# Gram products of two samples in column halves, with larger units, twelve look-ups and a turned last layer

## The chip, the cores and the metric

One core of one Trainium2 chip. The metric is the device time of one execution in microseconds; before the change it is 117.89 us, the median of three runs (117.34 to 118.39). Engines: TensorE (PE; PEld are its weight loads), VectorE (DVE), ScalarE (ACT), GpSimd (POOL), SyncE (SP); 16 DMA engines serve all queues.

## The reference

A recommendation tower. 512 samples each look up one row in each of 27 tables (row length 128); all pairwise dot products of a sample's 27 rows (351 of them) together with 16 dense features go through three layers. All is fp32.

```python
e = jnp.stack([tbl_0[ids[:, 0]], ..., tbl_26[ids[:, 26]]], axis=1)   # (512, 27, 128)
dot = jnp.einsum('bnd,bmd->bnm', e, e)
z = dot.reshape(512, 27 * 27)[:, [i * 27 + j for j in range(1, 27) for i in range(j)]]
h = jnp.concatenate([z, dense_ctx], axis=1)                          # (512, 367)
h = jnp.maximum(h @ W_top1 + b_top1, 0.0)                            # (512, 512)
h = jnp.maximum(h @ W_top2 + b_top2, 0.0)                            # (512, 256)
y = h @ W_top3                                                       # (512, 1)
```

## The kernel before

The 512 samples are four tiles of 128. The work has two stages, and each engine runs its own list of instructions; semaphores tie the lists together.

**Stage 1, rows.** Sixteen tables are gathered: GpSimd issues one indirect DMA for each tile and table (L376, 64 of them, tile by tile, in four groups of four tables), and TensorE transposes a group's four blocks (`transposes`, L382) into `tr_ps`, from where VectorE (even groups) or ScalarE (odd groups) copies them into `embT` (L546), which holds each sample's vectors as columns. The other eleven tables have 1000 or 1250 rows and are looked up on TensorE instead (`look_up`, L402): SP loads the whole table (L316, L317) as 8 or 10 chunks of 125 rows, ScalarE rounds it to a high half `hi` (L659), VectorE subtracts for the low half `lo` (L588) and makes one-hot rows of the ids for all chunks but one (L582), ScalarE the last one (L666, L669). TensorE multiplies all chunks of `hi` (L417), then all of `lo` (L423), by the one-hots of all 512 samples; ScalarE copies the sum into `embT` (L637, `vectors`). The ids themselves are spread over the partitions by a product (`spread_ids`, L399), two tables ahead. `lo_ready` is counted once for a table (twice for each of the first two), and `AT_LOOKUP` (L219) puts six of the 16 groups of transposes between look-ups. Ahead of all this stand three warm-up products of zeros (L504).

After its last look-up VectorE clears two slots of `pairs` and the unused columns of `embT` (L595 to L597); the first Gram product waits for that.

**Stage 2, products and layers.** `STEPS` (L224 to L237) is one list that TensorE, VectorE and ScalarE all follow. A *unit* is 8 groups of 4 samples: for each group `gram` (L446) loads 122 columns of `embT` (four samples) as weights and streams 104 (the same samples' features 1 to 26), so that the wanted products lie in four blocks on the diagonal. Units go round two buffers in `gram_ps`, with a third of each tile in `acc` or, for the last tile, `tr_ps`. From a unit VectorE copies the blocks of samples 0 and 1 of the groups, ScalarE those of 2 and 3 (`move_pairs`, L539), eight copies each, into `pairs`. When all four units of a tile are copied, SP moves rows of `pairs` into free partitions by four small DMAs (L346), and loads the dense features of the tile after next once they have landed (L325); the next tile's moves also wait for those. Then come the layers: `h1` (L461; its slot that needs no moved rows first), relu on ScalarE and VectorE (L694, L614), `h2` (L485), relu (L699, L619), `y` (L496: 128 columns of `h2T` as weights, the one column of W3 streamed). In `STEPS` the layer h1 of a tile follows the Gram products of the next tile.

Of the kernel before, what the change touches and what calls it, by code (L numbers as in the profile page):

```python
# [36 lines left out]
LOOKED_UP_TABLES = [4, 6, 3, 7, 8, 5, 11, 12, 15, 20, 21]  # L37
# [39 lines left out]
def build_tower(nc, ids, ids_looked_up, dense_ctx_t, tables, W1, b1, W2, b2, W3, out):  # L77
# [39 lines left out]
    WARM = 3  # L117
# [5 lines left out]
    UNITG = 8  # L123
    UNITS = P // (SG * UNITG)
    WIDTH = SG * (FEATS - 1)
    ROWS = QUAD * (SG - 1) + FEATS - 1

    with ExitStack() as ctx:
# [28 lines left out]
        h2T = sb("h2T", [P, 2, H2C, P])  # L157
        y_sb = sb("y_sb", [P, TILES])
# [8 lines left out]
        gram_ps = pb("gram_ps", [P, 2, UNITG, P])  # L167
# [51 lines left out]
        AT_LOOKUP = {2: ORDER[0], 3: ORDER[1], 5: ORDER[2], 7: ORDER[3], 8: ORDER[4], 9: ORDER[5]}  # L219

        def tr(t, groups):
            return [("transposes", t, g) for g in groups if (t, g) in ORDER[len(AT_LOOKUP):]]

        STEPS = tr(1, [2]) + [("gram", 0, 0)] + tr(1, [3]) + [("gram", 0, n) for n in range(1, UNITS)]  # L224
        for t in range(1, TILES - 1):
            STEPS += [("gram", t, 0)] + [("y", t - 2, None)] * (t >= 2) + [("gram", t, 1)] + tr(t + 1, [0])
            STEPS += [("gram", t, 2)] + tr(t + 1, [1]) + [("gram", t, 3), ("h1", t - 1, None)]
            if t + 1 < TILES - 1:
                STEPS += tr(t + 1, [2, 3]) + [("h2", t - 1, None)]
            else:  # L230
                STEPS += tr(t + 1, [2]) + [("h2", t - 1, None)] + tr(t + 1, [3]) + [("y", t - 1, None)]
        t = TILES - 1
        STEPS += [("gram", t, u) for u in range(UNITS)]


        STEPS += [("h1", t - 1, None), ("h1 unmoved slot", t, None), ("h2", t - 1, None), ("h1", t, None),
                  ("y", t - 1, None), ("h2", t, None), ("y", t, None)]  # L237
# [9 lines left out]

        def one_hot(k, c):

            return onehot[0:ROWS_K, k % 2, batch * c:batch * (c + 1)]  # L250

        def spread_ps(k):

            return gram_ps[:, k % 2, 0:4, :].rearrange("p u c -> p (u c)")[:, 0:batch]
# [13 lines left out]
        SPARE = 2  # L268
        Y_AT = 3 * P + WIDTH

        def unit_buffer(t, n):

            if n == SPARE:
                return 2 if t < LAST else 3
            return (t + (0, 1, None, 0)[n]) % 2

        def unit_ps(t, n):

            if n == SPARE:
                return (acc[:, :, :].rearrange("p b (g c) -> p (b g) c", c=P) if t < LAST  # L280
                        else tr_ps[:, :, :, :].rearrange("p b g c -> p (b g) c"))
            return gram_ps[:, unit_buffer(t, n), :, :]

        def copied_units(t, n):

            for u in reversed(range(UNITS * t + n)):
                if unit_buffer(u // UNITS, u % UNITS) == unit_buffer(t, n):
                    return u + 1
            return 0

        def h1_ps(t, n):
            return acc[:, n // 2, P * (n % 2):P * (n % 2 + 1)] if t < LAST else gram_ps[:, n // 2, 4 * (n % 2), :]
# [14 lines left out]
        def _(sp):  # L307
            def load_table(k):
                f, r = LOOKED_UP[k], k % RING
                if k >= RING:  # L310

                    sp.wait_ge(lo_ready, parts_to(k - RING + 1))
# [42 lines left out]
            sp.wait_ge(stored, 16)  # L355
# [25 lines left out]
        def _(pe):  # L381
# [20 lines left out]
            def look_up(k):  # L402
# [16 lines left out]
                for c in range(CHS[k]):  # L419
                    for n, part in enumerate(parts(k)):  # L420
                        if c == part.start:
                            pe.wait_ge(lo_ready, parts_to(k) + n + 1)
# [4 lines left out]
            def gram(t, n):  # L427
# [4 lines left out]
                if t == 0 and n == SPARE:  # L432
# [11 lines left out]
                for g in range(UNITG):  # L444
                    p0 = SG * (UNITG * n + g)
                    last = nc.tensor.matmul(unit_ps(t, n)[0:ROWS, g, 0:WIDTH], vectors[:, QUAD * p0:QUAD * p0 + ROWS],  # L446
                                            embT[:, t, p0:p0 + SG, 1:FEATS], start=True, stop=True)
                last.then_inc(gram_done, 1)

            def h1(t, slots):  # L450

                copied = UNITS * (t + 1) + (SPARE + 1 if t < LAST - 1 else 0)
                pe.wait_ge(pairs_by_dve, copied)
                pe.wait_ge(pairs_by_act, copied)
                pe.wait_ge(w1_loaded, 16)
                for n in range(H1C):
# [10 lines left out]
            def h2(t):  # L467
# [8 lines left out]
                if t == LAST - 1:  # L476

                    pe.wait_ge(pairs_by_dve, UNITS * LAST + SPARE + 1)
                    pe.wait_ge(pairs_by_act, UNITS * LAST + SPARE + 1)
# [9 lines left out]
            def y(t):  # L489
                if t == LAST - 1:  # L490

                    pe.wait_ge(relu1_by_act, 2 * TILES)
# [5 lines left out]
                last.then_inc(y_done, 1)  # L498

            pe.wait_ge(blank_ready, 1)
            for _ in range(WARM):
                nc.tensor.matmul(tr_ps[:, 1, 0, :], blank[:, :], blank[:, :], start=True, stop=True)  # L504
# [5 lines left out]
            spread_ids(1)  # L510
            for k in range(NK):
# [5 lines left out]
            for kind, t, arg in STEPS:  # L517
# [10 lines left out]
                elif kind == "y":  # L528
                    y(t)

        def move_pairs(copy, t, n, s):
# [19 lines left out]
        def _(dve):  # L551
# [20 lines left out]
            for k in range(NK):  # L572
# [11 lines left out]
                for n, c in enumerate(parts(k)):  # L584
# [5 lines left out]
                    last.then_inc(lo_ready, 1)  # L590
# [7 lines left out]
            for kind, t, arg in STEPS:  # L598
# [17 lines left out]
                elif kind == "h2":  # L616

                    dve.wait_ge(h2_done, 2 * t + 2)
                    nc.vector.tensor_scalar(h2T[:, t % 2, 1, :], h2_ps(t, 1), b2_sb[:, 1:2], 0.0,  # L619
                                            ALU.add, ALU.max).then_inc(relu2_by_dve, 1)  # L620

            dve.wait_ge(y_done, TILES)
            nc.vector.tensor_copy(y_sb[:, LAST - 1:TILES], gram_ps[:, 0, 0, LAST - 1:TILES]).then_inc(y_copied, 1)

        @block.scalar
        def _(act):
# [51 lines left out]
            for kind, t, arg in STEPS:  # L678
# [10 lines left out]
                elif kind == "h1":  # L689

                    act.wait_ge(weights_loaded, 16 * 4)
                    for n in (0, 1):
                        act.wait_ge(h1_done, h1_read(t, n))
                        nc.scalar.activation(h1T[:, t % 2, n, :], h1_ps(t, n), ACT.Relu,  # L694
                                             bias=b1_sb[:, n:n + 1]).then_inc(relu1_by_act, 1)
                elif kind == "h2":

                    act.wait_ge(h2_done, 2 * t + 1)
                    nc.scalar.activation(h2T[:, t % 2, 0, :], h2_ps(t, 0), ACT.Relu,  # L699
                                         bias=b2_sb[:, 0:1]).then_inc(relu2_by_act, 1)  # L700

            act.wait_ge(y_done, LAST - 1)
            nc.scalar.copy(y_sb[:, 0:LAST - 1], acc[:, 0, Y_AT:Y_AT + LAST - 1]).then_inc(y_copied, 1)
# [39 lines left out]
```

## Time and profile before

| | |
|---|---|
| median of three runs | 117.89 us |
| lowest, highest | 117.34, 118.39 us |
| profiled execution: span from first to last instruction | 115.4 us |
| its own time beside the span | not given by the page |
| TensorE busy | 108.6 us, 94% |
| VectorE, ScalarE, GpSimd busy | 83.7, 76.4, 67.8 us |
| granted TensorE clock, mean | 0.999 |
| HBM read | 11.77 MB |

The profile is of one execution. Matmuls are pipelined and their ends are modelled, so the spacing of instructions says more than their busy time. The chain of waits is followed back from the last instruction, at each step to what released it. "Idle before" is what an engine waited just ahead of a group, with what ended most of it.

### The profile page before, as it was taken

To read this page: it belongs to the slowest core of one execution; us is meant where nothing else is said; L and a number is where in the kernel's file an instruction comes from. 1 tells how busy PE (TensorE), PEld (TensorE's weight loads), DVE (VectorE), ACT (ScalarE), POOL (GpSimd) and SP (SyncE) were. 2 spreads that over 40 slices of the span, in tenths; PEclk is the share of its full clock that TensorE was granted. 3 is DMA by queue.
4 is the path that set the end of the run, shared out by engine and by line. 5 is a ranking of instruction groups with operands and counts; after the bars stand their busy time and mean duration, and the time that the engine had idled before them with its cause. 6 is when DMAs were issued, how large, how long until landed. Compare 5 with 4: busy or idle time off the path is not lost.

```text
span 115.4 us, 2207 instructions
## 1 busy us (share of the span) xinstructions
PE 108.6 (94%) x729; PEld 96.9 (84%) x729; DVE 83.7 (73%) x287; ACT 76.4 (66%) x208; POOL 67.8 (59%) x72
## 2 busy tenths in 40 slices
PE   5599999999989999999799999999999989999991
PEld 4377886888768888887699899999999989999891
DVE  4699699996999996998858989542895416962121
ACT  5456997789958989984369977822778127971210
POOL 2777777777777777787777777776776000000000
PEclk9999999999999999999999999999999999999999
DMA  2898774886548769930221222221221100001000
GB/s 62 252 290 214 165 204 83 230 216 155 129 124 173 196 162 298 351 101 23 77 45 45 71 62 58 64 71 50 60 60 45 40 9 3 0 0 21 0 6 1
DMA packets 5661, 12.16 MB, mean 105 GB/s; under 512 B 2251, under 2 KB 2987, under 8 KB 5522
## 3 DMA queue, kind: packets, MB, share of 16 engines
q1 hardware_dynamic: 3580, 7.80, 25.0%
q0 software_dynamic: 2048, 4.20, 14.5%
q8 instruction: 6, 0.10, 0.4%
q14 instruction: 5, 0.04, 0.1%
q10 hardware_dynamic: 22, 0.02, 0.1%
HBM read 11.77 MB, written 0.00 MB: 102 GB/s over the span
## 4 chain that ended last, share of the span: by engine, by line
PE 70%; DVE 13%; DMA 6%; ACT 5%; issue 2%; SPq 2%
PE gram_ps L446 15%; PE acc L423 14%; PE acc L461 10%; PE acc L417 10%; DMA table<-in_tbl 6%; DVE onehot L582 5%; PE tr_ps L390 5%; PE acc L485 5%; DVE pairs L539 4%; PE gram_ps L461 3%; PE acc L446 3%; DVE lo L588 3%; ACT embT L637 2%; PE tr_ps L485 2%; PE tr_ps L446 1%
## 5 line engine op out<-in xcount | busy, mean ns | idle before, releaser
L376 POOL DMA_INDIRECT emb<-in_tbl,ids_sb x64 | 67.0, 1047 | 20.5 <-issue 19.2
L582 DVE TENSOR_SCALAR onehot<-idrel 125x512 fp32r<-125x512 f32 x81 | 29.1, 429 | 2.9 <-ACT idrel L651 2.8
L417 PE MATMUL acc<-onehot,hi 125*128 125x512 f32 x92 | 25.1, 419 | 1.0 <-DVE onehot L582 1.0
L539 DVE COPY pairs<-gram_ps 26x48 f32<-26x48 f32 (+1 forms) x96 | 19.5, 204 | 8.4 <-PE gram_ps L446 7.1
L539 ACT COPY pairs<-gram_ps 26x48 f32<-26x48 f32 (+1 forms) x96 | 18.7, 194 | 8.5 <-PE gram_ps L446 7.4
L423 PE MATMUL acc<-onehot,lo 125*128 125x512 f32 x92 | 23.4, 397 | 0.6 <-DVE lo L588 0.6
L446 PE MATMUL gram_ps<-embT 128*122 128x104 f32 x192 | 22.3, 270 | 1.2 <-ACT embT L637 0.7
L446 PEld LDWEIGHTS gram_ps<-embT 128*122 128x122 f32 x192 | 21.3, 187 | 1.7 <-ACT embT L637 0.9
L417 PEld LDWEIGHTS acc<-onehot,hi 125*128 125x128 f32 x92 | 17.7, 199 | 5.4 <-ACT hi L659 2.1
L423 PEld LDWEIGHTS acc<-onehot,lo 125*128 125x128 f32 x92 | 17.4, 191 | 5.4 <-DVE lo L588 1.8
L637 ACT COPY embT<-acc 128x512 f32<-128x512 f32 (+2 forms) x12 | 12.3, 1041 | 6.8 <-PE acc L423 6.8
L588 DVE TENSOR_TENSOR lo<-table,hi 125x256 fp32r<-125x256 f32 x46 | 16.3, 412 | 0.0
L659 ACT CAST hi<-table 125x1024 fp32r<-125x1024 f32 (+2 forms) x13 | 12.3, 949 | 3.7 <-DMA table<-in_tbl 3.7
L461 PE MATMUL acc<-pairs,w_sb 128*128 128x128 f32 x96 | 11.4, 277 | 0.0
L461 PEld LDWEIGHTS acc<-pairs,w_sb 128*128 128x128 f32 x96 | 10.9, 192 | 0.2
L390 PE MATMUL tr_ps<-ident,emb 128*128 128x128 f32 x64 | 9.4, 272 | 0.0
L390 PEld LDWEIGHTS tr_ps<-ident,emb 128*128 128x128 f32 x64 | 7.7, 142 | 0.9
L666 ACT ACTIVATE near<-idrel,chunk 125x512 f32<-125x512 f32 x11 | 8.0, 730 | 0.0
L669 ACT ACTIVATE onehot<-near 125x512 fp32r<-125x512 f32 x11 | 7.0, 633 | 0.3
L546 ACT COPY embT<-tr_ps 128x512 f32<-128x512 f32 x8 | 4.9, 610 | 3.0 <-PE tr_ps L390 2.9
L651 ACT ACTIVATE idrel<-gram_ps,base_f 125x512 f32<-125x512 f32 x10 | 6.8, 682 | 0.0
L614 DVE TENSOR_SCALAR h1T<-acc,b_sb 128x128 f32<-128x128 f32 x6 | 1.8, 347 | 5.9 <-PE acc L461 5.9
(51 smaller groups left out, 84.2 us busy)
## 6 DMA issues: line engine op xcount, KB each, us to landing
table<-in_tbl SPq DMA_DIRECT2D x8, 480.0 KB
table<-in_tbl SPq DMA_DIRECT2D x2, 600.0 KB
emb<-in_tbl,ids_sb POOLq DMA_INDIRECT x64, 3.5
w_sb<-in_W SPq DMA_DIRECT2D x1, 1024.0 KB
w_sb<-in_W SPq DMA_DIRECT2D x1, 512.0 KB, 8.9
table<-in_tbl SPq DMA_DIRECT2D x2, 240.0 KB
pairs<-pairs SPq DMA_DIRECT2D x16, 15.0 KB
table<-in_tbl SPq DMA_DIRECT2D x8, 20.0 KB
```

The costliest lines, as they stand in the source:

```text
L376: pool.indirect_dma_start(emb[:, t % EMB_RING, gathered_features.index(f), :], None, tables[f], bass.IndirectOffsetOnAxis(ids_sb[:, t, f:f ...
L390: last = nc.tensor.transpose(tr_ps[:, n % 2, k, :], emb[:, t % EMB_RING, first + k, :], ident[:, :])
L417: nc.tensor.matmul(acc[:, b, 0:batch], hi[0:ROWS_K, b, c, :], one_hot(k, c), start=(c == 0), stop=False)
L423: last = nc.tensor.matmul(acc[:, b, 0:batch], lo[0:ROWS_K, b, c, :], one_hot(k, c), start=False, stop=(c == CHS[k] - 1))
L446: last = nc.tensor.matmul(unit_ps(t, n)[0:ROWS, g, 0:WIDTH], vectors[:, QUAD * p0:QUAD * p0 + ROWS], embT[:, t, p0:p0 + SG, 1:FEATS], star ...
L461: last = nc.tensor.matmul(h1_ps(t, n), w1_sb[:, a, P * n:P * (n + 1)], pairs[:, t % 2, a + MOVED_SLOTS, :], start=(a == UNMOVED), stop=(a ...
L485: last = nc.tensor.matmul(h2_ps(t, m), w2_sb[:, c, P * m:P * (m + 1)], h1T[:, t % 2, c, :], start=(c == 0), stop=(c == H1C - 1))
L539: last = copy(pairs[QUAD * q:QUAD * q + FEATS - 1, t % 2, a:SLOTS, c0:c0 + UNITG], src.rearrange("r g a -> r a g"))
L582: nc.vector.tensor_scalar(one_hot(k, c), idrel[0:ROWS_K, b, 0:batch], float(c), None, ALU.is_equal).then_inc(onehot_by_dve, 1)
L588: last = nc.vector.tensor_tensor(lo[0:ROWS_K, b, two, :], table[0:ROWS_K, r, two, :], hi[0:ROWS_K, b, two, :], ALU.subtract)
L637: nc.scalar.copy(embT[:, tiles, :, LOOKED_UP[k]], src[:, tiles, :]).then_inc(vectors_out, 1)
L659: nc.scalar.copy(hi[0:ROWS_K, b, c, :], table[0:ROWS_K, r, c, :]).then_inc(hi_ready, 1)
```

## The change

- **Gram products in halves.** A group of four samples becomes two products of two samples: 58 columns of weights and 52 streamed columns each, written to PSUM partitions 0 to 57 and 64 to 121. The four blocks then take 52 columns, not 104, so a unit becomes 16 groups in the same PSUM space, a tile has two units, and each copy moves 16 groups. All units go round the two buffers of `gram_ps`.
- **`STEPS` is written out.** h1 of tile 0 now follows the Gram products of tile 1 and one group of transposes; h1 of tile 1 comes ahead of the Gram products of tile 2, h1 of tile 2 ahead of those of tile 3. h1 of tiles 1 and 2 also waits for the second relu of the tile before.
- **Twelve look-ups.** Table 9 (1250 rows, 10 chunks) is looked up and no longer gathered, and eight groups of transposes, all of tiles 0 and 1, lie between look-ups.
- **`lo_ready`** is counted for every two chunks.
- **The last layer** is turned round: W3's column is the weight, 128 columns of `h2T` are streamed; tiles 0 to 2 go in one batch and are stored ahead, tile 3 by itself. Samples are dealt to tiles in order, so that a tile's outputs are one row.
- **Warm-up**: four products ahead instead of three, and three more behind the first two spreads of ids.

```diff
-LOOKED_UP_TABLES = [4, 6, 3, 7, 8, 5, 11, 12, 15, 20, 21]
+LOOKED_UP_TABLES = [4, 6, 3, 7, 8, 5, 11, 12, 9, 15, 20, 21]
...
-    WARM = 3
+    WARM = 4
+    WARM_AGAIN = 3
...
-    UNITG = 8
+    HALF = SG // 2
+    UNITG = 16
     UNITS = P // (SG * UNITG)
-    WIDTH = SG * (FEATS - 1)
-    ROWS = QUAD * (SG - 1) + FEATS - 1
+    WIDTH = HALF * (FEATS - 1)
+    ROWS = QUAD * (HALF - 1) + FEATS - 1
...
-        h2T = sb("h2T", [P, 2, H2C, P])
-        y_sb = sb("y_sb", [P, TILES])
+        h2T = sb("h2T", [P, TILES, H2C, P])
+        y_sb = sb("y_sb", [P, 2, P])
...
-        gram_ps = pb("gram_ps", [P, 2, UNITG, P])
+        gram_ps = pb("gram_ps", [P, 2, UNITG, P // 2])
...
-        AT_LOOKUP = {2: ORDER[0], 3: ORDER[1], 5: ORDER[2], 7: ORDER[3], 8: ORDER[4], 9: ORDER[5]}
...
+        AT_LOOKUP = {2: ORDER[0], 3: ORDER[1], 5: ORDER[2], 6: ORDER[3], 7: ORDER[4], 8: ORDER[5], 10: ORDER[6],
+                     11: ORDER[7]}
+        STEPS = [("gram", 0, 0), ("gram", 0, 1), ("transposes", 2, 0), ("gram", 1, 0), ("gram", 1, 1),
+                 ("transposes", 2, 1), ("h1", 0, None), ("transposes", 2, 2), ("h2", 0, None), ("transposes", 2, 3),
+                 ("h1", 1, None), ("gram", 2, 0), ("transposes", 3, 0), ("gram", 2, 1), ("h2", 1, None),
+                 ("transposes", 3, 1), ("transposes", 3, 2), ("h1", 2, None), ("transposes", 3, 3),
+                 ("gram", 3, 0), ("gram", 3, 1), ("h2", 2, None), ("h1 unmoved slot", 3, None), ("y", 2, None),
+                 ("h1", 3, None), ("h2", 3, None), ("y", 3, None)]
...
+        def pieces_to(k):
+            return sum(CHS[:k]) // 2
...
         def unit_ps(t, n):
...
+            return gram_ps[:, n, :, :]
         def copied_units(t, n):
...
+            return max(UNITS * (t - 1) + n + 1, 0)
...
         def y_ps(t):
-            return acc[:, 0, Y_AT + t:Y_AT + t + 1] if t < LAST - 1 else gram_ps[:, 0, 0, t:t + 1]
+            return tr_ps[QUAD * t:QUAD * t + 1, 0, 1, :] if t < LAST else tr_ps[0:1, 1, 1, :]
...
+            rows = out.rearrange("(t p) o -> t (p o)", t=TILES)
+            sp.wait_ge(y_copied, 1)
+            sp.dma_start(rows[0:LAST, :], y_sb[0:QUAD * (LAST - 1) + 1:QUAD, 0, :]).then_inc(stored, 16)
             sp.wait_ge(y_copied, 2)
-            sp.dma_start(out.rearrange("(p t) o -> p (t o)", t=TILES), y_sb[:, :]).then_inc(stored, 16)
+            sp.dma_start(rows[LAST:TILES, :], y_sb[0:1, 1, :]).then_inc(stored, 16)
...
+                    if c % 2 == 0:
+                        pe.wait_ge(lo_ready, pieces_to(k) + c // 2 + 1)
...
                 for g in range(UNITG):
-                    p0 = SG * (UNITG * n + g)
-                    last = nc.tensor.matmul(unit_ps(t, n)[0:ROWS, g, 0:WIDTH], vectors[:, QUAD * p0:QUAD * p0 + ROWS],
-                                            embT[:, t, p0:p0 + SG, 1:FEATS], start=True, stop=True)
+                    for h in range(2):
+                        p0 = SG * (UNITG * n + g) + HALF * h
+                        last = nc.tensor.matmul(unit_ps(t, n)[P // 2 * h:P // 2 * h + ROWS, g, 0:WIDTH],
+                                                vectors[:, QUAD * p0:QUAD * p0 + ROWS],
+                                                embT[:, t, p0:p0 + HALF, 1:FEATS], start=True, stop=True)
...
             def h1(t, slots):
...
+                if 0 < t < LAST:
+                    pe.wait_ge(relu2_by_act, t)
+                    pe.wait_ge(relu2_by_dve, t)
...
-            def y(t):
+            def y(tiles):
                 for m in range(H2C):
-                    pe.wait_ge((relu2_by_act, relu2_by_dve)[m], t + 1)
-                    last = nc.tensor.matmul(y_ps(t), h2T[:, t % 2, m, :], w3_sb[:, m:m + 1],
-                                            start=(m == 0), stop=(m == H2C - 1))
+                    pe.wait_ge((relu2_by_act, relu2_by_dve)[m], tiles[-1] + 1)
+                    for t in tiles:
+                        last = nc.tensor.matmul(y_ps(t), w3_sb[:, m:m + 1], h2T[:, t, m, :],
+                                                start=(m == 0), stop=(m == H2C - 1))
...
             spread_ids(0)
             spread_ids(1)
+            warm_up(WARM_AGAIN)
...
-                col = (FEATS - 1) * s + QUADS * a + q - 2
+                col = (FEATS - 1) * (s % HALF) + QUADS * a + q - 2
```

## Rows read from the trace of the kernel before

**Rows 1.** The page, part 1: busy time, share of the span, instructions.

```profile
PE 108.6 (94%) x729; PEld 96.9 (84%) x729; DVE 83.7 (73%) x287; ACT 76.4 (66%) x208; POOL 67.8 (59%) x72
```

**Rows 2.** Table by stretch: us; busy per engine and instructions; clock, DMA share, GB/s.

```profile
5.00:56.70 51.70, 50.10 (x221) 40.10 (x222) 48.39 (x134) 42.52 (x60) 40.72 (x37) 1.00 0.68 180
56.70:115.40 58.70, 55.65 (x500) 54.93 (x500) 33.01 (x146) 31.95 (x146) 24.54 (x27) 1.00 0.15 36
```

**Rows 3.** The chain of waits, first stage: start us, us, what.

```profile
3.12 6.44 DMA table<-in_tbl
...
18.30 2.56 PE acc L423 x10
...
43.31 0.44 PE tr_ps L390 x4
43.75 1.84 PE acc L417 x8
```

**Rows 4.** The same chain, second stage.

```profile
97.58 1.71 PE tr_ps L446 x16
...
100.99 3.59 PE acc L461 x32
...
107.39 2.92 PE gram_ps L461 x24
```

**Rows 5.** Timeline, weight loads: start, us, engine, line, shapes, count, idle before.

```profile
110.04 0.53 PEld L496 LDWEIGHTS gram_ps<-w_sb,h2T 128*128 128x128 f32 x4
...
110.48 1.87 PEld L485 LDWEIGHTS acc<-h1T,w_sb 128*128 128x128 f32 x16
```

**Rows 6.** The same timeline, weight loads of the warm-up.

```profile
1.05 1.36 PEld L504 LDWEIGHTS tr_ps<-blank 128*128 128x128 f32 x6 [1.05 <-DVE blank L557]
```

**Rows 7.** Timeline of VectorE in the look-ups and after them.

```profile
13.36 3.22 DVE L582 TENSOR_SCALAR onehot<-idrel 125x512 fp32r<-125x512 f32 x9 [0.93 <-ACT idrel L651]
...
16.50 1.75 DVE L588 TENSOR_TENSOR lo<-table,hi 125x256 fp32r<-125x256 f32 x5
...
18.17 2.54 DVE L582 TENSOR_SCALAR onehot<-idrel 125x512 fp32r<-125x512 f32 x7
...
21.97 0.68 DVE L546 COPY embT<-tr_ps 128x512 f32<-128x512 f32 x1
...
53.40 0.27 DVE L595 MEMSET pairs<- 128x256 f32 x1
...
54.42 2.19 DVE L597 MEMSET embT<- 128x2560 f32 x1 [0.48 <-issue]
```

**Rows 8.** Groups by line and shape, VectorE: count | busy us, mean ns | idle before.

```profile
L539 DVE COPY pairs<-gram_ps 26x56 f32<-26x56 f32 x48 | 10.0, 209 | 0.7
L539 DVE COPY pairs<-gram_ps 26x48 f32<-26x48 f32 x48 | 9.5, 198 | 7.7 <-PE gram_ps L446 7.1
...
L546 DVE COPY embT<-tr_ps 128x512 f32<-128x512 f32 x8 | 5.4, 675 | 0.1
```

**Rows 9.** Timeline of GpSimd, the last gather issued.

```profile
88.23 0.94 POOL L376 DMA_INDIRECT emb<-in_tbl,ids_sb  x1 [0.30 <-issue]
```

**Rows 10.** Timeline of VectorE, copies of the last unit.

```profile
101.24 1.72 DVE L539 COPY pairs<-gram_ps 26x48 f32<-26x48 f32 x8
```

**Rows 11.** Timeline of SP, the moves of rows and the loads behind them.

```profile
74.18 3.01 SPq L346 DMA_DIRECT2D pairs<-pairs  x4
78.46 0.65 SPq L325 DMA_DIRECT2D pairs<-in_ctx_t  x2
...
102.99 2.96 SPq L346 DMA_DIRECT2D pairs<-pairs  x4
```

**Rows 12.** DMA issues: the final store; KB, us from issue to landing.

```profile
out_y<-y_sb SPq DMA_DIRECT2D x1, 2.0 KB, 1.4
```

**Rows 13.** Table by stretch, the end; the clock column is the granted share.

```profile
113.40:115.20 1.80, 0.00 (x0) 0.00 (x0) 0.16 (x1) 0.00 (x0) 0.00 (x0) 1.00 0.04 1
115.30:115.40 0.10, 0.00 (x0) 0.00 (x0) 0.00 (x0) 0.00 (x0) 0.00 (x0) 0.50 0.00 0
```

More of the change, by code:

```diff
@@ L218, in build_tower @@
         ORDER = [(t, g) for t in range(TILES) for g in range(NFG)]
-        AT_LOOKUP = {2: ORDER[0], 3: ORDER[1], 5: ORDER[2], 7: ORDER[3], 8: ORDER[4], 9: ORDER[5]}
[L221 to L237, printed above, removed]
+        AT_LOOKUP = {2: ORDER[0], 3: ORDER[1], 5: ORDER[2], 6: ORDER[3], 7: ORDER[4], 8: ORDER[5], 10: ORDER[6],
+                     11: ORDER[7]}
+        assert TILES == 4 and len(AT_LOOKUP) == 2 * NFG
+        STEPS = [("gram", 0, 0), ("gram", 0, 1), ("transposes", 2, 0), ("gram", 1, 0), ("gram", 1, 1),
[4 more added lines that the diff above has]
+                 ("h1", 3, None), ("h2", 3, None), ("y", 3, None)]
         MOVES = QUADS
@@ L252, in spread_ps @@
         def spread_ps(k):
-            return gram_ps[:, k % 2, 0:4, :].rearrange("p u c -> p (u c)")[:, 0:batch]
+            return gram_ps[:, k % 2, 0:8, :].rearrange("p u c -> p (u c)")[:, 0:batch]
         def own(k):
@@ L267, in build_tower @@
         LAST = TILES - 1
[L268 to L275, printed above, removed]
         def unit_ps(t, n):
[L279 to L282, printed above, removed]
+            return gram_ps[:, n, :, :]
         def copied_units(t, n):
[L286 to L289, printed above, removed]
+            return max(UNITS * (t - 1) + n + 1, 0)
         def h1_ps(t, n):
-            return acc[:, n // 2, P * (n % 2):P * (n % 2 + 1)] if t < LAST else gram_ps[:, n // 2, 4 * (n % 2), :]
+            return (acc[:, n // 2, P * (n % 2):P * (n % 2 + 1)] if t < LAST
+                    else gram_ps[:, n // 2, 8 * (n % 2):8 * (n % 2) + 2, :]
+                    .rearrange("p g c -> p (g c)"))
         def h2_ps(t, m):
@@ L310, in load_table @@
                 if k >= RING:
-                    sp.wait_ge(lo_ready, parts_to(k - RING + 1))
+                    sp.wait_ge(lo_ready, pieces_to(k - RING + 1))
                 src = tables[f].rearrange("(p c) d -> p c d", c=CHS[k])
@@ L431, in gram @@
                     pe.wait_ge(pads_zeroed, 1)
-                if t == 0 and n == SPARE:
+                if t == 1 and n == 0:
                     pe.wait_ge(vectors_out, NK + 1)
@@ L528, in _ @@
                 elif kind == "y":
-                    y(t)
+                    y(range(LAST) if t < LAST else [t])
         def move_pairs(copy, t, n, s):
@@ L589, in _ @@
                                                        hi[0:ROWS_K, b, two, :], ALU.subtract)
-                    last.then_inc(lo_ready, 1)
+                        last.then_inc(lo_ready, 1)
                 if k - 1 in AT_LOOKUP:
@@ L695, in _ @@
                                              bias=b1_sb[:, n:n + 1]).then_inc(relu1_by_act, 1)
+                elif kind == "y" and t < LAST:
+                    act.wait_ge(y_done, 1)
+                    nc.scalar.copy(y_sb[0:QUAD * (LAST - 1) + 1, 0, :],
+                                   tr_ps[0:QUAD * (LAST - 1) + 1, 0, 1, :]).then_inc(y_copied, 1)
                 elif kind == "h2":
                     act.wait_ge(h2_done, 2 * t + 1)
-                    nc.scalar.activation(h2T[:, t % 2, 0, :], h2_ps(t, 0), ACT.Relu,
+                    nc.scalar.activation(h2T[:, t, 0, :], h2_ps(t, 0), ACT.Relu,
                                          bias=b2_sb[:, 0:1]).then_inc(relu2_by_act, 1)
-            act.wait_ge(y_done, LAST - 1)
-            nc.scalar.copy(y_sb[:, 0:LAST - 1], acc[:, 0, Y_AT:Y_AT + LAST - 1]).then_inc(y_copied, 1)
 def kernel(**inputs):
@@ L712 @@
     tiles = ids.shape[0] // P
-    by_group = ids.reshape(QUADS, P // QUADS, tiles, -1).transpose(1, 0, 2, 3).reshape(P, tiles, -1)
+    by_group = ids.reshape(tiles, QUADS, P // QUADS, -1).transpose(2, 1, 0, 3).reshape(P, tiles, -1)
     places = [(PLACES[i], PLACES[j]) for j in range(len(PLACES)) for i in range(j)]
@@ L719 @@
         "ids_looked_up": by_group[:, :, LOOKED_UP].transpose(2, 1, 0).reshape(-1, ids.shape[0]),
-        "ctx_t": ctx.reshape(P, tiles, -1).transpose(2, 1, 0),
+        "ctx_t": ctx.reshape(tiles, P, -1).transpose(2, 0, 1),
         "W1": laid_w1(inputs["W_top1"], pair_rows),
```

27 lines of the change are left out of this document (10 added, 17 removed).

## The prediction, made before the result was known

> **What bounds the kernel now.** I read the page's busy shares first: TensorE is busy for 94% of the span [rows 1]. Busy time says little of a pipelined engine, so the table by stage came next: from 56.7 us on, TensorE and its weight loads are both busy for some 55 of 58.7 us, VectorE for only 33 [rows 2]. So there are two stages. In the first (look-ups, to 56.7) the chain of waits starts at a table's DMA and then runs over three engines [rows 3]; TensorE and VectorE are nearly level there [rows 2]. In the second (Gram products and layers) TensorE has the chain almost alone.
>
> What sets TensorE's pace in the second stage? A Gram instruction with 122 stationary and 104 moving columns takes 1.71 / 16 = 0.107 us in the chain, one of the layers (128 and 128) 3.59 / 32 = 0.112 [rows 4]. A product of the last layer has 128 stationary columns but one moving, and its four loads still fill 110.04 to 110.48, 0.11 each [rows 5]. So the weight load sets the pace, not the moving columns: some 0.87 ns per stationary column. (An fp32 product stands as two instructions, hence 16 for a unit of 8 groups.)
>
> **Warm-up.** The early weight loads stand 1.36 / 6 = 0.227 us apart, twice the later spacing, so TensorE starts at half speed [rows 6]. Filling the holes should raise the clock earlier. I cost the gain at nothing: the chain passes a table's DMA, 3.12 to 9.56, and then ScalarE, and VectorE starts its one-hots of the third table at 13.36 whatever TensorE does [rows 3, 7]. Without that cover some ten early products of 0.23 us at full speed would each win as much again, 2.3 us.
>
> **Twelve look-ups.** VectorE decides. A 10-chunk table takes it 13.36 to 18.17 = 4.8 us, an 8-chunk one 18.17 to 21.97 = 3.8, a copy of transposes 0.6 [rows 7, 8]. After 13.36 come three tables of ten, seven of eight and four copies: 14.4 + 26.6 + 2.4 = 43.4, to 56.8. The three clearings ahead of the first Gram product, 53.40 to 56.61 in the trace of before = 3.2 us, end at 60.0 [rows 7]; with small waits I take **60.3**. TensorE hides behind it: lo_ready now counts pairs of chunks, so the ten lo products of the third table need not wait until 18.30 but run beside the five subtractions and end at some 19 [rows 3, 7]; then 152 products and seven spreads of 0.23 and seven groups of transposes of 0.44 [rows 3] are 39.7, to 58.7, and ScalarE's last copy ends at some 59.3. The second stage starts 3.6 us late. Four gathers fewer on GpSimd win nothing: the last of 64 is issued at 88.23 [rows 9], and the transposes that need the last come later than that in either kernel.
>
> **Gram products in halves.** A group of four samples now needs four loads of 58 columns instead of two of 122. By columns, four in a row cost what two did, 0.213 us a group; side by side in the two column halves, half, 0.107. No row shows half-width loads, so these are the two ends. Below the lower end nothing goes with two halves; above the upper one lies a product that has to wait for its load, but in the rows the next load runs under the current product. I take 0.107, because the nearest thing the rows show is that work on separate parts of the engine overlaps: a unit of 16 groups is then 1.71 us, against 3.41. The Trainium skill (TensorEngine Tiling, Key Properties) says that tiles operate independently and that different tiles can execute loads and products in parallel; by it the sum below stands, by the rows' loads, each behind the one before, it would be the 124.3 us of the third rival. No run here shows tiles yet. TensorE's 27 us of Gram work fall to 14 in my case.
>
> **Copies.** Half as many, twice as long: 26x96 and 26x112 instead of 26x48 and 26x56. VectorE's price per element, from 56 elements (209 ns) to 512 (675 ns), is 1.02 ns [rows 8], so 250 and 266 ns; four of each, and the 0.09 us that eight copies take beyond their means (1.72 us [rows 10]), make 2.15 us a unit. The ends are 1.73 (only the count matters) and 3.4 (no saving); I take 2.15, by the slope. ScalarE is slightly quicker.
>
> **Waits.** After a tile's last copy SP issues four moves of rows; 74.18 to 78.46, when the context that waits for them goes out, are 4.3 us [rows 11]. The next tile's moves wait for that context: an issue of 0.3 and a small transfer's 1.4, 1.7 us [rows 11, 12]. In the kernel before, the next tile's four Gram units (6.8 us) lie between a tile's moves and its h1 and hide them. In the new order h1 stands one unit or less behind the copies. With two buffers where there were three or four, the first units of tile 1 also wait for the copies of tile 0. Adding the rows, with TensorE's own work checked beside each step:
>
> - 60.3 + first unit 1.7 + 0.2 to release it + copies of two units 4.3 = 66.5; moves 4.3 = 70.8. TensorE, through with its four units and the transposes, has waited some 2 us.
> - Context 1.7, moves of tile 1 4.3 = 76.8. TensorE gets there as late: h1 of tile 0 3.4, transposes and h2 2.6, and the added wait of h1 for the relu of the tile before, 77.0. Queued behind that wait are the Gram products of tile 2, and behind them VectorE's copies.
> - h1 of tile 1 3.6 = 80.6; unit and release 1.9; copies 2.15, a copy of transposes 0.7, copies 2.15 = 87.4; moves 4.3 = 91.7. TensorE has nothing for about 4 us; the last transposes and both units of tile 3 are queued behind h1 of tile 2.
> - That h1 30 x 0.112 = 3.4, last transposes and their copy 1.0 = 96.1; unit 1.9, copies 4.3 = 102.3, where the trace of before has 102.99 [rows 11]; moves 4.3 = 106.6.
> - From h1 of the last tile (107.39) to the end, 115.4, are 8.0 us [rows 4]; the y product of tile 2 (0.3) now lies ahead, under the moves, and the final copy is 0.1 longer: 7.8. End at **114.4**.
>
> The turned last layer costs nothing: its weight load is one column, its 128 moving columns fill the same 0.11, the batch of three lies under the moves of the last tile, and of the two stores only the second ends the run. The saving of 13 us on TensorE comes out as 1 us, since copies and moves take over the chain. The page gives no time of its own for the profiled execution beside its span of 115.4; the median of the runs is 117.89, 2.5 more, and I add that: 116.9, say **117.0 us**. A change of under 1% (116.7 to 119.1) cannot be told from none here.
>
> **Rivals.**
>
> - *Copies stay cheap (faster).* If 26x112 costs hardly more than 26x56, six units of copies on the chain save 0.42 each: span 111.9, time 114.4. For it: from 48 to 56 elements only 11 ns are added to 198 [rows 8], so the fixed part is large. Against: the row with 512 elements.
> - *The clock falls in a wait (slower).* Its place is the wait for the moves of tile 2, about 4 us without a product. At the end of the trace the granted clock went from 1.00 to 0.50 within 2 us of the last product [rows 13]; for it speaks that the second stage has no such pause so far, against it only that one end is little evidence. Then h1 of tile 2 goes at 0.227 instead of 0.112: 30 x 0.115 = 3.4, span 117.8, time 120.3. It decides if the clock falls before 91.7.
> - *Halves one after another (slower).* Units of 3.41, and TensorE is the bound: 60.3 + four units and transposes 14.5 = 74.8; h1, h2, transposes 6.2 = 81.0; relu 0.2, h1 3.6 = 84.8; units of tile 2 and transposes 7.2 = 92.0; copies and moves 6.6 = 98.7; h1 and transposes 4.4 = 103.1; two units 6.8 = 109.9; copies 2.3, moves and tail 12.1 = 124.3, time 126.8. For it: each load in the rows stands behind the one before. Against: those share all columns.
>
> In between, at 0.16 us a group, it would be about 120.
>
> **Chances.** Halves side by side and my chain 0.42; cheap copies 0.18; clock falls 0.12; one after another 0.23; a rate in between 0.05. The prediction is the first case. Faster by over 1%: the cheap copies and the lower part of my case (a start at 60.0, copies of 2.0), 0.18 + 0.17 = 0.35. Within 1%: the rest of my case and a little of the others, 0.27. Slower: 0.38. The range goes from 114.0 (cheap copies and no small waits in the first stage) to 126.8, the serial case; the first case alone is 115.8 to 118.4.
>
> **What would show it.** The spacing of half-width Gram products: 0.027 us on average right, 0.053 wrong. The first one at 60 to 61. Copies of 0.25 to 0.27 us. VectorE and DMA on the chain between Gram products and h1, and pauses of TensorE before h1 of tiles 0 and 2; the granted clock there. I am wrong if the moves land sooner than 4 us after the copies, or if the first stage ends before 59.

## The result, and the profile after

Slower: the median of four runs is 122.86 us (120.72 to 123.69), that of the kernel before 117.88, which makes 1.042. By the two faster of the four runs alone (120.72 and 122.51) the ratio is 1.032, with a 95% interval of 1.023 to 1.041. The profiled execution has a span of 121.9 us and took 123.69, 1.8 more. It is the longest of the four (spans of 118.9 to 121.9, mean granted clock 0.958 in three of them and 0.971 in the shortest), and the waits below are its own.

The page's busy shares and its clock row, over 40 slices of 3.05 us:

```profile
PE 105.2 (86%) x1010; PEld 90.8 (75%) x1010; DVE 79.3 (65%) x237; ACT 70.5 (58%) x149; POOL 62.0 (51%) x68
...
PEclk9999999999999999999999995999999869999689
```

Against [rows 1], TensorE has 3 us less to do in a longer span, and the clock row has three dips where before it had none. The table by stage, to set beside [rows 2]; the columns are window, length, then busy time and instructions of each engine, granted clock, DMA share, GB/s:

```profile
5.00:61.30 56.30, 53.50 (x245) 42.89 (x245) 53.88 (x148) 46.59 (x65) 43.50 (x43) 1.00 0.74 184
61.30:121.90 60.60, 47.80 (x750) 44.59 (x750) 23.11 (x81) 21.68 (x81) 16.00 (x17) 0.92 0.10 26
```

The second stage starts at 61.3 instead of 56.7. It now takes 60.6 us, where it took 58.7, though TensorE works in only 47.8 of them, and at a mean clock of 0.92. Where most of the other 13 us lie is told by TensorE's own timeline (start, duration, line, tiles, weights, count; in brackets how long the engine had been idle and for what):

```profile
14.76 0.66 PE L378 MATMUL tr_ps<-ident,emb 128*128 128x128 f32 x4 [0.66 <-DMA emb<-in_tbl,ids_sb]
...
61.32 3.62 PE L434 MATMUL gram_ps<-embT 128*58 128x52 f32 x128 [1.67 <-ACT embT L627]
...
70.02 0.39 PE L453 MATMUL acc<-pairs,w_sb 128*128 128x128 f32 x2
72.88 5.07 PE L453 MATMUL acc<-pairs,w_sb 128*128 128x128 f32 x30 [2.48 <-DMA pairs<-pairs]
...
80.71 3.81 PE L453 MATMUL acc<-pairs,w_sb 128*128 128x128 f32 x32 [0.21 <-DVE h2T L609]
...
95.83 5.24 PE L453 MATMUL acc<-pairs,w_sb 128*128 128x128 f32 x30 [3.42 <-DMA pairs<-pairs]
...
112.85 4.54 PE L453 MATMUL gram_ps<-pairs,w_sb 128*128 128x128 f32 x24 [2.72 <-DMA pairs<-pairs]
```

In the second stage three things are to be seen (the row at 14.76, a short wait for a gather, comes back below). A unit of 16 groups, 64 instructions, takes 1.8 us (128 in 3.62), 0.028 each: the halves do run side by side. Three times, ahead of h1 of tiles 0, 2 and 3, TensorE waits 2.5 to 3.4 us for the moves of `pairs`. And each h1 behind such a wait is slow: 5.07 and 5.24 us for 30 instructions and 4.54 for 24, where h1 of tile 1, with no such wait, does 32 in 3.81 and [rows 4] has 32 in 3.59. The granted clock in those three places, same columns as above:

```profile
72.50:75.90 3.40, 3.02 (x14) 3.02 (x15) 0.10 (x1) 0.31 (x1) 2.79 (x3) 0.51 0.22 60
96.40:99.80 3.40, 3.40 (x19) 3.40 (x18) 0.00 (x0) 0.62 (x2) 0.00 (x0) 0.51 0.00 0
113.50:116.90 3.40, 3.40 (x19) 3.40 (x18) 0.35 (x1) 0.73 (x2) 0.00 (x0) 0.50 0.02 5
```

About 0.5 of 2.4 GHz is the lower level, 1.2 GHz. By an estimate from the mean clocks, 0.958 over 121.9 us is some 10.2 us at half speed (0.042 x 121.9 / 0.5), three such stretches, and 0.971 over 118.9 is 6.9, two: the shortest run probably had one fall fewer. The chain of waits for tile 3 shows what lies ahead of the third (start, duration, what):

```profile
107.82 0.27 DVE pairs L529
108.11 0.28 DVE pairs L529
108.40 0.73 SPq L331
109.17 0.72 SPq L331
109.94 0.72 SPq L331
110.70 2.02 DMA pairs<-pairs
112.85 4.54 PE gram_ps L453 x24
```

Copies, the issues of the moves, a transfer: 108.40 to 112.72 is the 4.3 us of [rows 11], and nothing of TensorE is left to lie beside it but the unmoved slot of h1 and a small batch.

SP's timeline, finally, for tiles 0 and 1 (L331 the moves, L310 the context that waits for them):

```profile
67.65 3.18 SPq L331 DMA_DIRECT2D pairs<-pairs  x4
72.86 0.62 SPq L310 DMA_DIRECT2D pairs<-in_ctx_t  x2
75.22 3.05 SPq L331 DMA_DIRECT2D pairs<-pairs  x4
79.62 0.62 SPq L310 DMA_DIRECT2D pairs<-in_ctx_t  x2
```

Moves to context is 5.2 us, context to the next moves 2.4, those moves 4.4.

### The profile page after: what moved, and what is told of

The parts are those of the page before. It is cut to its first block, busy times and chain, and to the rows that moved or that the text cites. A ratio compares the mean times of both kernels' runs of the same rounds, so it can differ in the third digit from the quotient of the medians.

```text
span 121.9 us, 2656 instructions
## 1 busy us (share of the span) xinstructions
PE 105.2 (86%) x1010; PEld 90.8 (75%) x1010; DVE 79.3 (65%) x237; ACT 70.5 (58%) x149; POOL 62.0 (51%) x68
## 4 chain that ended last, share of the span: by engine, by line
PE 56%; DMA 13%; DVE 11%; POOL 6%; SPq 5%; issue 4%; ACT 1%; DVEq 0%
PE acc L405 14%; PE acc L410 14%; PE acc L453 12%; DVE pairs L529 10%; DMA emb<-in_tbl,ids_sb 6%; POOL emb L364 6%; DMA pairs<-pairs 6%; SPq L331 5%; PE gram_ps L434 5%; PE gram_ps L453 4%; PE tr_ps L378 3%; PE acc L473 3%; DMA ids_sb<-in_ids 2%; PE gram_ps L387 1%; ACT embT L627 1%
## 5 line engine op out<-in xcount | busy, mean ns | idle before, releaser
L364 POOL DMA_INDIRECT emb<-in_tbl,ids_sb x60 | 61.2, 1020 | 19.4 <-issue 17.7
L572 DVE TENSOR_SCALAR onehot<-idrel 125x512 fp32r<-125x512 f32 x90 | 32.4, 428 | 1.9 <-ACT idrel L641 1.8
L529 ACT COPY pairs<-gram_ps 26x96 f32<-26x96 f32 (+1 forms) x64 | 15.2, 238 | 9.7 <-PE gram_ps L434 9.0
L529 DVE COPY pairs<-gram_ps 26x96 f32<-26x96 f32 (+1 forms) x64 | 16.5, 258 | 6.4 <-PE gram_ps L434 5.5
L453 PE MATMUL acc<-pairs,w_sb 128*128 128x128 f32 x96 | 15.0, 324 | 6.4 <-DMA pairs<-pairs 5.9
L453 PEld LDWEIGHTS acc<-pairs,w_sb 128*128 128x128 f32 x96 | 14.2, 236 | 7.2 <-DMA pairs<-pairs 6.3
L434 PE MATMUL gram_ps<-embT 128*58 128x52 f32 x512 | 14.9, 217 | 2.5 <-ACT embT L627 1.7
L434 PEld LDWEIGHTS gram_ps<-embT 128*58 128x58 f32 x512 | 14.2, 133 | 3.7 <-ACT embT L627 2.1
L453 PE MATMUL gram_ps<-pairs,w_sb 128*128 128x128 f32 x32 | 5.7, 354 | 3.5 <-DMA pairs<-pairs 2.7
L453 PEld LDWEIGHTS gram_ps<-pairs,w_sb 128*128 128x128 f32 x32 | 5.3, 262 | 4.0 <-issue 3.0
## 6 DMA issues: line engine op xcount, KB each, us to landing
w_sb<-in_W SPq DMA_DIRECT2D x1, 512.0 KB, 10.2
```

The source lines that it names most:

```text
L364: pool.indirect_dma_start(emb[:, t % EMB_RING, gathered_features.index(f), :], None, tables[f], bass.IndirectOffsetOnAxis(ids_sb[:, t, f:f ...
L434: last = nc.tensor.matmul(unit_ps(t, n)[P // 2 * h:P // 2 * h + ROWS, g, 0:WIDTH], vectors[:, QUAD * p0:QUAD * p0 + ROWS], embT[:, t, p0:p ...
L453: last = nc.tensor.matmul(h1_ps(t, n), w1_sb[:, a, P * n:P * (n + 1)], pairs[:, t % 2, a + MOVED_SLOTS, :], start=(a == UNMOVED), stop=(a ...
L529: last = copy(pairs[QUAD * q:QUAD * q + FEATS - 1, t % 2, a:SLOTS, c0:c0 + UNITG], src.rearrange("r g a -> r a g"))
L572: nc.vector.tensor_scalar(one_hot(k, c), idrel[0:ROWS_K, b, 0:batch], float(c), None, ALU.is_equal).then_inc(onehot_by_dve, 1)
```

## The experiments

**Is it the clock?** Theory one: the half-speed stretches make the difference, the new order by itself is about neutral. Its rival: the order and the late start make it, and the clock adds nothing that the waits don't hide. The first kernel keeps every wait and fills them with products of zeros, into a part of `acc` that nobody reads:

```diff
+            def fill(n):
+                for _ in range(n):
+                    nc.tensor.matmul(acc[:, 1, 3 * P:4 * P], blank[:, :], blank[:, :], start=True, stop=True)
...  # in h1(t), after the waits for copies and relu
+                if len(slots) >= UNMOVED:
+                    fill({0: 10, 2: 15, 3: 10}.get(t, 0))
```

> The changed kernel with products of zeros put into TensorE's three pauses ahead of h1 of tiles 0, 2 and 3 (10, 15 and 10 of them, into an unused part of PSUM; the output is the same). Theory A (the clock falls in the pauses, and each fall costs 1.7 to 1.9 us on the chain): granted clock 0.99 or more, h1 of tile 0 in 3.4 us instead of 5.1, span 116 to 117, time 118 to 119, no longer slower than before by over 1%. Theory B (order: the chain of copies and moves alone is longer, half-speed layers hide under the next moves): the clock holds but the time stays at 121 to 123.

Measured: 118.72 us, ratio 1.008 (1.004 to 1.013); span 117.4, granted clock 1.000 throughout. So of the loss of 3.2%, some 2.3 points hang on the falls of the clock (4.1 us by the medians of all runs): useless work in the gaps makes the kernel faster. It is still not faster than before. This kernel is also the prediction's first case as it was meant, with the clock kept, and so shows which of its terms were off. SP's timeline and then the chain of waits:

```profile
66.59 3.18 SPq L331 DMA_DIRECT2D pairs<-pairs  x4
71.80 0.62 SPq L310 DMA_DIRECT2D pairs<-in_ctx_t  x2
74.20 3.05 SPq L331 DMA_DIRECT2D pairs<-pairs  x4
79.69 0.62 SPq L310 DMA_DIRECT2D pairs<-in_ctx_t  x2
```

```profile
60.27 1.93 PE gram_ps L434 x64
...
76.53 3.14 DMA pairs<-pairs
79.71 3.62 PE acc L460 x30
83.33 1.87 PE gram_ps L434 x64
...
94.65 3.62 PE acc L460 x30
...
109.96 2.94 PE gram_ps L460 x24
```

**One fill only.** Fifteen zero products ahead of h1 of tile 2 alone, the only place where the prediction had put a fall:

```diff
+                    fill({2: 15}.get(t, 0))
```

> The changed kernel with products of zeros in the one pause that the prediction named, ahead of h1 of tile 2 (15 of them). If each fall of the clock costs about the same: no fall there, h1 of tile 2 in 3.6 us instead of 5.2, a gain of 1.5 to 2 us, time 120.5 to 121.5; what is left to the run with all three pauses filled (118.7) is the other two. If that one pause holds the whole cost, 118 to 119.

Measured: 119.87 us (119.55 to 122.67), ratio 1.018 (1.010 to 1.025), between the kernel with all three fills and the one with none, and between the two expectations. In the profiled execution, the longest of its four, the filled place keeps its clock (32 instructions of h1 in 4.08 us), and the other two do not:

```profile
72.30:75.70 3.40, 3.40 (x18) 3.40 (x18) 0.11 (x1) 0.37 (x2) 2.48 (x4) 0.50 0.22 50
109.90:116.70 6.80, 6.11 (x29) 6.14 (x30) 0.70 (x2) 0.73 (x2) 0.00 (x0) 0.50 0.00 1
```

The other three runs have a mean clock of 1.00, 0.986 and 0.986; by the same estimate as above, 0.986 over 117.7 us is 3.3 us at half speed, one stretch. The same program, then, falls once, twice or not at all in the unfilled places. How often it falls is not settled by the program alone, so this run puts no price on one fall.

**Is it the order?** The last transposes and the two Gram units of tile 3 go ahead of h1 of tile 2, so that they lie beside its moves. Nothing else is changed:

```diff
-                 ("transposes", 3, 1), ("transposes", 3, 2), ("h1", 2, None), ("transposes", 3, 3),
-                 ("gram", 3, 0), ("gram", 3, 1), ("h2", 2, None), ...
+                 ("transposes", 3, 1), ("transposes", 3, 2), ("transposes", 3, 3),
+                 ("gram", 3, 0), ("gram", 3, 1), ("h1", 2, None), ("h2", 2, None), ...
```

> The changed kernel with one thing moved in the list of steps: the last transposes and both Gram units of tile 3 stand ahead of h1 of tile 2 again. Theory C (h1 behind a tile's own moves is what puts four trips of copies and moves in a row): the pause ahead of h1 of tile 2 is filled with work, the last copies end some 6.5 us earlier, one fall of the clock goes too, time 114 to 116. Theory D (the twelfth look-up, which starts the second stage 4.6 us late, is what makes it slower): 120 or more.

Measured: 111.94 us (110.34 to 112.63), beside 117.39 of the kernel before on the same chip. Three steps moved past one other are worth 11 us, the falls included: beside the filled kernel (118.72), which has none, 6.8 are left. TensorE's timeline:

```profile
71.79 3.62 PE L476 MATMUL acc<-pairs,w_sb 128*128 128x128 f32 x30 [2.50 <-DMA pairs<-pairs]
...
95.00 3.84 PE L476 MATMUL acc<-pairs,w_sb 128*128 128x128 f32 x32
98.67 2.32 PE L496 MATMUL tr_ps<-h1T,w_sb 128*128 128x128 f32 x16
```

h1 of tile 2 starts at 95.00, about as early as in the filled kernel (94.65), without a wait for moves, and with both units of tile 3 already done: the units, their copies and moves, 10.8 us of chain from 99.21 to 109.96 in the filled kernel, now lie beside other work of TensorE. The pauses of tiles 2 and 3 are gone, and so are their falls. Behind the 2.50 us that are left the clock holds in this execution; one of the other three has a mean clock of 0.985, by the estimate above one fall.

**Do the halves overlap only because they alternate?** The two loops of a unit are exchanged: first all 16 products into the lower partitions, then all 16 into the upper.

```diff
-                for g in range(UNITG):
-                    for h in range(2):
+                for h in range(2):
+                    for g in range(UNITG):
```

> The changed kernel with the loops of a Gram unit exchanged: first all 16 products into the lower column half, then all 16 into the upper, so that neighbours share columns. Same products, same output. If loads overlap only between different column halves: 0.053 us from one Gram instruction to the next, a unit of 3.4 us, 27 us of Gram work in all, time 125 to 130. If a load of 58 columns is cheap by itself: 0.027 us as in the changed kernel, and no change in time.

Measured: 128.16 us (127.06 and 129.26). The chain, to be set beside the 128 instructions in 3.62 us above:

```profile
60.31 6.49 PE gram_ps L434 x128
66.80 0.59 PE tr_ps L378 x4
67.39 6.45 PE gram_ps L434 x128
```

6.49 / 128 = 0.051 us each: the same products, in other turns, one load behind the other. It is the prediction's third rival made real (124.3 of span worked out, 125.2 measured).

**The halves alone,** in the kernel before (units, order, look-ups, warm-up and copies as they were):

```diff
-                    p0 = SG * (UNITG * n + g)
-                    last = nc.tensor.matmul(unit_ps(t, n)[0:ROWS, g, 0:WIDTH], ...
+                    for h in range(2):
+                        p0 = SG * (UNITG * n + g) + 2 * h
+                        last = nc.tensor.matmul(unit_ps(t, n)[64 * h:64 * h + QUAD + FEATS - 1, g, ...], ...
```

> The kernel before with the column halves alone: every group of four samples as two products of two, written to the same places of the same units, so that copies, order, look-ups and last layer stay. If TensorE is the bound of the second stage there: units of 0.86 us, span 111.6 by the rows (copies become the next bound), time 113 to 115. If the copies hold the chain at once or the clock falls in new pauses: 117 to 119.

Measured: 114.71 us (114.57 to 115.05), ratio 0.976 (0.971 to 0.981). Of some 13 us of TensorE's work that the halves save, 2.7 come out; the copies of 0.21 us take the chain over, as expected. And here too a fall, 66.1 to 69.5, behind a wait of TensorE for copies (2.27 us):

```profile
64.00:66.10 2.10, 0.19 (x7) 0.22 (x9) 1.96 (x10) 1.96 (x11) 1.51 (x2) 1.00 0.24 62
66.10:69.50 3.40, 3.40 (x54) 2.97 (x52) 2.81 (x15) 2.82 (x15) 2.77 (x3) 0.50 0.28 71
```

**Twelve or eleven look-ups?** Three kernels: the changed one with eleven, the one before with twelve, and (below) the best order with eleven.

```diff
-LOOKED_UP_TABLES = [4, 6, 3, 7, 8, 5, 11, 12, 9, 15, 20, 21]
+LOOKED_UP_TABLES = [4, 6, 3, 7, 8, 5, 11, 12, 15, 20, 21]
...
-        AT_LOOKUP = {..., 8: ORDER[5], 10: ORDER[6], 11: ORDER[7]}
+        AT_LOOKUP = {..., 8: ORDER[5], 9: ORDER[6], 10: ORDER[7]}
```

> The changed kernel with eleven look-ups as before (table 9 gathered again, the eight groups of transposes still all between look-ups). Theory A (the chain of copies and moves begins where the look-ups end, so the twelfth costs its full time, 3.6 us by VectorE's rows): first Gram product at 56 to 57, time 118 to 120. Theory B (the twelfth pays for itself, since four gathers fewer let tile 3 be transposed earlier): 122 or more.

Measured: 118.42 us (116.84 to 119.82), ratio 0.999 (0.993 to 1.005); mean clocks of 0.94 to 0.97, so the falls remain. The time is that of theory A. The first Gram product starts at 57.28, 3 to 4 us ahead of the kernels with twelve.

```diff
-LOOKED_UP_TABLES = [4, 6, 3, 7, 8, 5, 11, 12, 15, 20, 21]
+LOOKED_UP_TABLES = [4, 6, 3, 7, 8, 5, 11, 12, 9, 15, 20, 21]
```

> The kernel before with the twelfth look-up alone. By VectorE's rows the second stage starts 3.6 to 4.5 us later; TensorE is the bound there and loses nothing back but a few transposes: time 120.5 to 122. If gathers were holding the end of the kernel before, 118 or less.

Measured, in the kernel before: 122.13 us (121.72 to 122.61), ratio 1.036 (1.029 to 1.042), first Gram product at 62.51 where it stood at 56.72, +5.8. The expectation was 3.6 to 4.5. In the best order below the table costs 4.1 there (60.17 against 56.05); what makes the difference isn't shown. TensorE still waits for VectorE's low halves in this kernel (line, releaser, total us, times, longest; up to 62 us):

```profile
PE acc L423 <- DVE lo L588: 1.9, 3, 0.9
```

The changed kernel has no such wait.

**The warm-up.** The changed kernel with the warm-up of before:

```diff
-    WARM = 4
+    WARM = 3
...
-            warm_up(WARM_AGAIN)
```

> The changed kernel with the warm-up of before (three products, none behind the spreads). If the first tables' DMA and VectorE hide the early products, as costed in the prediction: the clock rises some 5 us later, the first Gram product comes at the same time within 0.3 us, and the time stays that of the changed kernel, 121 to 123. If the earlier clock is worth something: 1 to 2 us longer.

Measured: 124.13 us (122.45 to 124.33), ratio 1.050 (1.040 to 1.060); first Gram product at 62.51. In total time the intervals touch (1.041 and 1.040), so the times alone don't separate it from the changed kernel; the trace is plainer. Its chain of waits is on TensorE from 5.38 on, and starts at half the pace:

```profile
5.38 4.13 PE acc L405 x8
9.51 2.84 PE acc L410 x8
12.36 0.24 PE gram_ps L387
12.59 1.85 PE acc L405 x8
```

With the new warm-up the same sixteen instructions take 5.40 to 9.80 instead of 5.38 to 12.19. Of these 2.4 us, 1.2 are left at the first Gram product of the profiled execution (61.32 against 62.51), since the changed kernel's execution lost about 1 us to waits for two gathers, at 14.8 and at 20.3; without them, in four other kernels with the new warm-up and twelve look-ups, it stands at 60.2 to 60.3. So the earlier clock is worth something, as the second expectation had it.

**A better order.** Both units of a tile, wherever its vectors are there, go ahead of the h1 of the tile before, and six zero products close the one gap left, ahead of h1 of tile 0:

```diff
+        STEPS = [("gram", 0, 0), ("gram", 0, 1), ("transposes", 2, 0), ("gram", 1, 0), ("transposes", 2, 1),
+                 ("gram", 1, 1), ("transposes", 2, 2), ("transposes", 2, 3), ("h1", 0, None), ("gram", 2, 0),
+                 ("h2", 0, None), ("gram", 2, 1), ("transposes", 3, 0), ("h1", 1, None), ("transposes", 3, 1),
+                 ("h2", 1, None), ("transposes", 3, 2), ("transposes", 3, 3), ("gram", 3, 0), ("gram", 3, 1),
+                 ("h1", 2, None), ("h2", 2, None), ("h1 unmoved slot", 3, None), ("y", 2, None),
+                 ("h1", 3, None), ("h2", 3, None), ("y", 3, None)]
...
+                    fill({0: 6}.get(t, 0))
```

> The changed kernel with another list of steps: all transposes of tile 2 ahead of h1 of tile 0, the Gram units of tile 2 around h2 of tile 0 and so ahead of h1 of tile 1, the last transposes and Gram units of tile 3 ahead of h1 of tile 2; six products of zeros in the one pause left, ahead of h1 of tile 0. By adding the rows: copies of tile 3 done at 95, span 107 to 110, time 109.5 to 112, better than one step moved alone (111.9) by up to 1.5; the clock holds. If the moves of tile 1 under the gathers set the pace, the same as that, 111.5 to 112.5.

> The list of steps of the run before this one with eleven look-ups. Theory A (once the order is right the gathers of tile 3 set the end: the last of 64 lands about 5 us later than the last of 60): TensorE waits for a gather ahead of the last transposes, time 113 to 115, slower than with twelve by 2 to 4. Theory B (the look-up just costs its 3.6 us): 106 to 108.

Measured: with twelve look-ups **108.93 us** (108.55 to 110.10), ratio 0.928 (0.920 to 0.936), span 106.7, clock 1.000; with eleven 110.09 (109.71 to 110.35), ratio 0.935 (0.929 to 0.941). It beats both kernels. What TensorE waits for from 56 us on, in the first (line, releaser, total us, times, longest):

```profile
PE gram_ps L457 <- ACT embT L657: 1.7, 1, 1.7
PE gram_ps L457 <- DVE embT L566: 0.6, 1, 0.6
PE gram_ps L457 <- issue: 0.2, 1, 0.2
```

No moves and no copies of `pairs` are in it. The twelfth look-up costs some 4 us at the start (60.17 against 56.05) and still pays in the end. TensorE's timeline of the kernel with eleven shows why:

```profile
68.25 0.66 PE L401 MATMUL tr_ps<-ident,emb 128*128 128x128 f32 x4 [2.91 <-DMA emb<-in_tbl,ids_sb]
```

It is through with tiles 0 and 1 before the gathers of tile 2 have landed, waits 2.9 us for them, and the clock falls at 68.8, so that fills and h1 of tile 0 take 6.6 us instead of 5.3. Four gathers more on GpSimd, and the fall behind them, take back the lead of the start. With twelve look-ups the time came out 0.6 us under the range expected, with eleven between the two theories.

## Why the prediction was wrong, point by point

Two steps of the prediction failed: it kept the clock at full speed in its first case, where it fell at three waits, and it put the moves and the context of tiles 0 and 1 at 10.3 us, where they took 12.0 to 13.1. A third, that VectorE decides the first stage, had the number right and the reason wrong in part.

- **Halves side by side:** right, 0.028 us each. The Trainium skill (TensorEngine Tiling, Key Properties) says that different tiles can run loads and products in parallel; the trace agrees, and only where neighbours lie in different halves (0.051 in turn).
- **Copies** of 26x96 and 26x112: right. On VectorE means of 247 and 268 ns (forecast 250 and 266), a unit from 63.28 to 65.43, 2.15 us as forecast. The cheap copies of the first rival did not show: the slope of [rows 8] held.
- **Start of the second stage:** the number held (60.3 forecast, 60.27 in the filled kernel, 61.32 in the profiled one with its late gather), its reason in part. VectorE's last clearing does release the first product: 59.03 and 2.19 us end at 61.22 in

```profile
59.03 2.19 DVE L587 MEMSET embT<- 128x2560 f32 x1 [0.48 <-issue]
```

  But ahead of it the chain runs over TensorE almost without a break from 20.3 us, and the 1 us that TensorE lost to two gathers came out whole at the clearing, which starts at 57.97 in the filled kernel. So the step in which TensorE "hides behind" VectorE, and with it "I cost the gain at nothing: the chain passes a table's DMA" fell: the chain was on TensorE, and the cover that the prediction named for the warm-up was gone. The twelfth table by itself did not move it, as in the kernel before with twelve TensorE still waits for `lo` (1.9 us). The changed kernel with the old warm-up differs from that one, in the look-ups, by the count of `lo_ready` and two more groups of transposes; which of these did it isn't tested. The 2.3 us that it gave for that case is about what the start shows (62.51 to 60.2), and that 60.3 held is in part luck: the gain put at nothing is in it.
- **The waits:** the mechanism was right, in both places named (ahead of h1 of tiles 0 and 2), and a third stood ahead of h1 of tile 3, whose wait the sum held but did not name as a pause. The mis-sized term is the way of tiles 0 and 1 over the queue. It was put at 4.3 + 1.7 + 4.3 = 10.3 us, by [rows 11] and [rows 12]. Measured, it was 5.2 + 2.4 + 5.5 = 13.1 in the filled kernel and 5.2 + 2.4 + 4.4 = 12.0 in the profiled one. At tiles 2 and 3, with the gathers over, the moves took the forecast 4.3 to 4.4. One row had been made into a price, and the trace of before has a second for the same thing, which the prediction passed over:

```profile
66.07 3.47 SPq L346 DMA_DIRECT2D pairs<-pairs  x4
70.95 0.63 SPq L325 DMA_DIRECT2D pairs<-in_ctx_t  x2
```

  That is 4.9 for tile 0. Over all the kernels here the moves of tiles 0 and 1 took 4.3 to 5.5 us, and the 4.28 of [rows 11] is the shortest of 24. The context was priced by a store at 1.7; that came true in two kernels, and was 2.4 in these two. That the gathers lengthen the moves is argued from this, not tested, as the 4.3 us too were beside gathers. From h1 of tile 1 on, every later step of the filled kernel lies 2.7 to 3.4 us behind the sum (79.71 against 77.0, 94.65 against 91.7, 109.96 against 106.6), and its end 3.0 (117.4 against 114.4): this one term, 2.8 us too small, is nearly the whole difference. So with the clock kept the kernel is already 0.8% slower than before, where a little faster was forecast (117.0 against 117.89).
- **The clock:** the step that cost most. The first case kept it at full speed; the second rival let it fall once, for the whole of h1 of tile 2, at 3.4 us and a chance of 0.12. It fell at three waits. The half-speed stretches were 3.4 us long, shorter than h1, so each cost half of that, some 1.6 us (5.24 against 3.62, 4.54 against 2.94), and only two and a part of the third reached the end: h1 of tile 0 lost 1.5 us, but the moves of tile 1 landed at 79.6 in any case, so of its delay 1.1 was left at 80.71. The Trainium skill (TensorE: Matmul & The Clock Gate, HAM oscillation) describes a kernel whose waits for a DMA send the clock down in each round; here the trace agrees at three waits for moves, and the fills show that it was them, though other runs have such waits with no fall behind them (last section).
- **Sum.** 114.4 forecast; 1.0 for the start (a late gather), 1.7 for moves and context of tiles 0 and 1, 1.1 + 1.6 + 1.6 for the falls, and a rest of 0.5 without a row of its own: 121.9. The distance from span to time was 1.8, not the 2.5 that I took from a median and an execution of its own; with 1.8 the forecast would have been 116.2, further off.
- **"Four gathers fewer win nothing":** true of the order as changed, wrong once the order lets TensorE come to tile 2 early (110.09 against 108.93).

What stays open: why the falls come in some executions of one program and not in others, how much of the longer moves is the gathers, and what moved the chain of the first stage onto TensorE.

## What to carry to other kernels

When the engine that set the pace gets cheaper by half, work the order out again: each transfer needs that engine's work of another tile beside it, and the place of three steps was worth 11 us here with the falls, four times what the halves alone brought to the old kernel. A wait of TensorE is to be priced twice, once as time and once as the slower products that may follow it; zero products in the gap are a quick test of the second price. A small transfer is priced by all rows of its kind, longest included, if the sum takes it several times in a row.

## What the runs showed of the hardware that I had not expected

- The length of one pause doesn't tell whether the clock falls behind it. After 2.48 us without a product it fell (the kernel after), and after 2.50, in the same place of the reordered kernel, it did not. So it is with two more pairs, where the time of the 30 products tells: 1.85 (one fill only, 5.24 us) against 1.86 (eleven look-ups, 3.62), and 3.42 (the kernel after, 5.24) against 3.43 (halves in turn, 3.62). Once it fell, it stayed at half for 3.4 us, or for 6.8 (one fill only). The first products behind 1.85, 1.86 and 3.43 us, each from its own run:

```profile
72.07 5.24 PE L460 MATMUL acc<-pairs,w_sb 128*128 128x128 f32 x30 [1.85 <-DMA pairs<-pairs]
...
68.23 3.62 PE L453 MATMUL acc<-pairs,w_sb 128*128 128x128 f32 x30 [1.86 <-DMA pairs<-pairs]
...
98.53 3.62 PE L453 MATMUL acc<-pairs,w_sb 128*128 128x128 f32 x30 [3.43 <-DMA pairs<-pairs]
```

- Weight loads of all 128 rows, with their products, follow at twice the pace if neighbours go to different halves of the columns: 0.028 us each, 0.051 if neighbours share a half. The Trainium skill (TensorE: Matmul & The Clock Gate, Part 3) lets a load overlap with running products only where the row group differs; here all loads use all rows and the pace doubles all the same, so the measurement decides.
